# Layer-norm sums taken on GpSimd in the middle stage, statistics one pair ahead, W by output columns, in a three-stage metaformer kernel

### Which function is being tuned?

```python
x = x + conv(ln_c(x), cheb, W1, W2, W3, bs, Vs, U1, U2, U3, be, Ve, Theta)   # 16 x 1024 x 12 x 16
t = to_tokens(x)                                  # 16 x 192 tokens x 1024
m = mean(t, axis=-1); v = var(t, axis=-1)
z = (t - m) / sqrt(v + 1e-5)
base_out = z @ W_base.T + b_base                  # 1024 x 1024
logits = z @ gate_W.T + gate_b                    # 10 experts, the top 2 with softmax weights
h = einsum('bsd,erd->bser', z, lora_down) * weights[..., None]
t = t + base_out + einsum('bser,edr->bsd', h, lora_up) / 4
x = from_tokens(t)
```

### Which lines change?

In the middle stage GpSimd also accumulates, per token and partition over the eight tiles, the sum of x and the sum of squared deviations from the first tile (four more instructions a slot, nine in the last slot of a batch, one or two in the first two); they go to a scratch. The feed-forward stage loads these two sums, and no longer reduces x, squares, or reduces the squares; mean and variance of pair `g + 1` are taken in the step of pair `g`, in a PSUM bank of their own for the variance. The centring of the next pair moves ahead of the copy of `hwt`. GpSimd multiplies `z` before it adds residuals, ScalarE's order follows. W is loaded in eight tiles of output columns, each row piece of 512 B, and a base product waits for its own tile. The relu output has one buffer in place of two, and the last two pairs come out of the loop.

```diff
+    st_d = nc.dram_tensor("stat_scratch", (B, P, 2, C), f32).ap()
...
+        hold = rsb("hold", [P, 8 * C])
+        x2t = hold[:, 0:2 * C].rearrange("p (h c) -> p h c", h=2)
+        stat = hold[:, 2 * C:4 * C].rearrange("p (h c) -> p h c", h=2)
+        ref, sd, sdd, sq1 = (hold[:, i * C:(i + 1) * C] for i in range(4, 8))
+        eight = rsb("eight", [P, 2])
...
+        STAT = 32
+        stat_at = [0, 1, 3, 7, 11, 15, 19, 23]
+        def stat_ops(pool, s_stat, base, j, stored):
+            n = [base + stat_at[j]]
+            def link(ins):
+                n[0] = n[0] + 1
+                ins.then_inc(s_stat, 1)
+                pool.wait_ge(s_stat, n[0])
+            xt_ = x2t[:, j % 2]
+            c8 = eight[:, 0:1].broadcast_to([P, C])
+            if j == 0:
+                link(nc.gpsimd.tensor_tensor(ref[:, :], xt_, eight[:, 1:2].broadcast_to([P, C]), ALU.mult))
+                return
+            if j == 1:
+                link(nc.gpsimd.tensor_tensor(sd[:, :], xt_, ref[:, :], ALU.subtract))
+                link(nc.gpsimd.tensor_tensor(sdd[:, :], sd[:, :], sd[:, :], ALU.mult))
+                return
+            link(nc.gpsimd.tensor_tensor(sq1[:, :], xt_, ref[:, :], ALU.subtract))
+            link(nc.gpsimd.tensor_tensor(sd[:, :], sd[:, :], sq1[:, :], ALU.add))
+            link(nc.gpsimd.tensor_tensor(sq1[:, :], sq1[:, :], sq1[:, :], ALU.mult))
+            link(nc.gpsimd.tensor_tensor(sdd[:, :], sdd[:, :], sq1[:, :], ALU.add))
+            if j == NT - 1:
+                link(nc.gpsimd.tensor_tensor(ref[:, :], ref[:, :], c8, ALU.mult))
+                link(nc.gpsimd.tensor_tensor(sdd[:, :], sdd[:, :], c8, ALU.mult))
+                link(nc.gpsimd.tensor_tensor(sq1[:, :], sd[:, :], sd[:, :], ALU.mult))
+                wait(pool, *stored)
+                link(nc.gpsimd.tensor_tensor(stat[:, 0], ref[:, :], sd[:, :], ALU.add))
+                link(nc.gpsimd.tensor_tensor(stat[:, 1], sdd[:, :], sq1[:, :], ALU.subtract))
...
+                            if j == 2 and not (isinstance(b, int) and b == 0):
+                                wait(sp, s_stat, STAT * b)
+                                sp.dma_start(st_d[b - 1], stat[:, :, :]).then_inc(s_sst, 16)
...
+                            nc.gpsimd.tensor_tensor(x2t[:, j % 2], conv[:, :], xres[:, j % 2], ALU.add).then_inc(s_x2, 1)
+                        def stats(b, j):
+                            wait(pool, s_x2, 8 * b + j + 1)
+                            stat_ops(pool, s_stat, STAT * b, j, (s_sst, 16 * b))
...
                             if not last:
                                 sig_low(b + (j + 1) // NT, (j + 1) % NT)
                             if not first:
                                 add(b - (j == 0), (j - 1) % NT)
+                                stats(b - (j == 0), (j - 1) % NT)
...
-                            wait(act, s_x2, n - 1)
...
+                            wait(act, s_x2, n)
+                            nc.scalar.activation(conv[:, :], p_d[:, j % 2, 0:C], ACT.Relu,
...
+                    def load_st(g):
+                        for i in range(2):
+                            sp.dma_start(st3[:, i].rearrange("p (q c) -> p q c", q=2), st_g[g, :, i]).then_inc(s["stl"], 16)
+                    load_st(0)
...
+                    for t in range(NT):
+                        sp.dma_start(wst[:, t], wt_c[:, :, t * P:(t + 1) * P]).then_inc(s_w[t], 16)
+                        if t == 1:
+                            sp.wait_ge(s["de"], 3)
+                            load_st(1)
                     sp.dma_start(bcol[:, :], a["up"][LK].rearrange("(t p) -> p t", p=P), allow_slow_non_contiguous=True).then_inc(s["bc"], 16)
...
+                            if t == 3 and ahead:
+                                wait(sp, s["de"], 3 * g + 6)
+                                load_st(g + 2)
...
+                    stat_ops(pool, s["stat"], -stat_at[NT - 1], NT - 1, (s["stat"], 0))
...
                         if g is not None:
                             wait(pool, s["newt"], NEWTON * g + NEWTON)
...
+                            wait(pool, s["xc"], g + 1)
                             for h in range(2):
                                 lo, hi = z_part(g, h)
                                 nc.gpsimd.tensor_tensor(zc[:, lo:hi], zc[:, lo:hi], ng3[:, :].unsqueeze(1).broadcast_to([P, hi - lo, TOK]),
                                                         ALU.mult).then_inc(s["z"], 1)
                         if pg is not None:
-                            for t in range(4, NT):
+                            for t in range(NT):
...
+                    def stats(g):
+                        dve.wait_ge(s["mean"], g + 1)
+                        nc.vector.scalar_tensor_tensor(de3[:, :], st3[:, 0], 0.125, p_m[:, 0:TOK], ALU.mult, ALU.subtract).then_inc(s["de"], 1)
+                        dve.wait_ge(s["de"], 3 * g + 1)
+                        nc.vector.scalar_tensor_tensor(sq3[:, :], de3[:, :], 64.0, de3[:, :], ALU.mult, ALU.mult).then_inc(s["de"], 1)
+                        dve.wait_ge(s["de"], 3 * g + 2)
+                        nc.vector.tensor_tensor(sq3[:, :], sq3[:, :], st3[:, 1], ALU.add).then_inc(s["de"], 1)
+                    def newton(g):
+                        dve.wait_ge(s["var"], g + 1)
+                        newton_rsqrt(dve, p_v[:, 0:TOK], 0.125, nv3[:, :], nb3[:, :], ng3[:, :], nh3[:, :], s["newt"], NEWTON * g, 1e-5)
+                    def centre(g, par):
+                        dve.wait_ge(s_x3[par], 16 * NT * ((g - par) // 2) + 16 * NT if isinstance(g, int) else 8 * NT * (g - par) + 16 * NT)
+                        dve.wait_ge(s["mean"], g + 1)
+                        wait(dve, s["zl"], 2 * g)
+                        wait(dve, s["zh"], 2 * g)
+                        nc.vector.tensor_tensor(zc[:, :, :], x3[:, par], p_m[:, 0:TOK].unsqueeze(1).broadcast_to([P, NT, TOK]),
+                                                ALU.subtract).then_inc(s["xc"], 1)
                     def step(g, par, pg):
                         peeled = isinstance(g, int) and g == 0
...
-                            nc.vector.tensor_reduce(sums3[:, :], x3[:, par].rearrange("p t c -> p c t"), AX.X, ALU.add).then_inc(s["sum"], 1)
+                        second = isinstance(g, int) and g == 1
+                        nxt = following(g)
+                        if peeled:
+                            stats(0)
+                            prepare()
+                            newton(0)
...
+                            if second:
+                                w_low(4, 6)
+                            elif g is not None:
+                                centre(g, par)
                             dve.wait_ge(s["hwtr"], pg + 1)
                             wait(dve, s["o"], 8 * pg)
                             nc.vector.tensor_copy(hwt[:, :], p_h[:, 0:TOK]).then_inc(s["hwt"], 1)
                         if g is None:
                             return
...
+                        if peeled or second:
+                            centre(g, par)
                         if peeled:
-                            w_low(0, 3)
-                        dve.wait_ge(s["sq"], g + 1)
-                        wait(dve, s["var"], g)
-                        nc.vector.tensor_reduce(sqs3[:, :], sq3[:, :, :].rearrange("p t c -> p c t"), AX.X, ALU.add).then_inc(s["sqs"], 1)
-                        dve.wait_ge(s["var"], g + 1)
-                        newton_rsqrt(dve, p_m[:, 0:TOK], 1.0, nv3[:, :], nb3[:, :], ng3[:, :], nh3[:, :], s["newt"], NEWTON * g, 1e-5)
-                        if peeled:
+                            dve.wait_ge(s["xc"], 1)
                             nc.vector.tensor_tensor(zc[:, 4:NT], zc[:, 4:NT], ng3[:, :].unsqueeze(1).broadcast_to([P, NT - 4, TOK]),
                                                     ALU.mult).then_inc(s["z0"], 1)
+                        if second:
+                            w_low(6, NT)
+                        if nxt is not None:
+                            stats(nxt)
+                        if peeled:
+                            w_low(0, 2)
                         for h in range(2):
                             dve.wait_ge(s["zh"], 2 * g + h + 1)
                             nc.vector.scalar_tensor_tensor(zx[:, par, 1, 4 * h:4 * h + 4], zc[:, 4 * h:4 * h + 4], Z_UP,
                                                            zx[:, par, 0, 4 * h:4 * h + 4], ALU.mult, ALU.subtract).then_inc(s["zl"], 1)
                         if peeled:
-                            w_low(3, NT)
-
-                    prepare()
+                            w_low(2, 4)
+                        if nxt is not None:
+                            newton(nxt)
                     pairs(dve, step)
...
+                            w_high(0, 2)
                             z_high(0)
                             z_high(1)
+                            w_high(2, NT)
+                            act.wait_ge(s["bc"], 16)
```

(138 more changed lines are left out.)

80 lines of the change are left out of this document (22 added, 58 removed).

### Where does the old version spend its time?

One profiled execution on the slowest core, in us unless ns is written; L12 is line 12 of the kernel. 1 busy time (PEld: TensorE's weight loads), 2 busy tenths in 40 slices (PEclk: granted clock), 3 DMA queues, 4 the chain that ended last, 5 costly groups with the idle time before them and its releaser, 6 DMA issues. The chain is left out here.

```text
span 3229.1 us, 57668 instructions
## 1 busy us (share of the span) xinstructions
PE 2966.2 (92%) x22216; PEld 1991.3 (62%) x22216; DVE 2033.3 (63%) x2679; ACT 1336.6 (41%) x1668; POOL 606.4 (19%) x445
## 2 busy tenths in 40 slices
PE   5899969999999999999999999999999999377778
PEld 4566646666666666666666666666666666244445
DVE  3777756665666666666666666666666666566654
ACT  3666634443434444444444444444444444212121
POOL 2232311111111111111111111111111111024233
PEclk9899989999999999999999999999999999689899
DMA  6444441212121211212121221211121220312221
GB/s 231 176 145 152 142 147 43 69 48 66 48 66 49 66 54 60 78 39 75 39 75 40 75 69 48 67 48 66 48 66 43 72 78 24 105 40 64 61 71 39
DMA packets 155325, 241.53 MB, mean 75 GB/s; under 512 B 17958, under 2 KB 100006, under 8 KB 154734
## 3 DMA queue, kind: packets, MB, share of 16 engines
q1 hardware_dynamic: 152366, 216.98, 20.8%
q0 software_dynamic: 2752, 21.34, 1.7%
HBM read 172.20 MB, written 66.06 MB: 74 GB/s over the span
## 5 line engine op out<-in xcount | busy, mean ns | idle before, releaser
L984 PE MATMUL p_b<-vt_split,sig 128*128 128x512 f16 x6144 | 1354.1, 380 | 4.4 <-POOL sig L822 4.4
L984 PEld LDWEIGHTS p_b<-vt_split,sig 128*128 128x128 f16 x6144 | 603.0, 98 | 706.3 <-issue 9.4
L1011 PEld LDWEIGHTS p_d<-y_split,p_split 128*128 128x128 f16 x9216 | 766.7, 98 | 34.3 <-issue 4.0
L1011 PE MATMUL p_d<-y_split,p_split 128*128 128x192 f16 x9216 | 784.1, 246 | 3.8 <-DVE p_split L867 3.8
L867 DVE TENSOR_TENSOR p_split<-p_k,p_split 128x1024 f16<-128x1024 f32 x384 | 595.8, 1577 | 72.3 <-ACT p_split L920 72.3
L857 DVE SCALAR_TENSOR_TENSOR p_k<-cheb,fac,p_c 128x1024 f32<-128x1024 f32 x384 | 478.6, 1274 | 8.3 <-PE p_c L994 8.3
L927 ACT ACTIVATE e_t<-p_b,nmx,fac 128x1024 f32<-128x1024 f32 x128 | 154.2, 1205 | 695.0 <-DVE nmx L876 695.0
L847 DVE SCALAR_TENSOR_TENSOR z<-p_a,fac,bs_tile 128x512 f32<-128x512 f32 x256 | 180.4, 747 | 405.9 <-PE p_a L972 400.4
L920 ACT ACTIVATE p_split<-p_k 128x1024 f16<-128x1024 f32 x384 | 389.8, 1046 | 24.2 <-DVE p_k L857 7.7
L822 POOL TENSOR_TENSOR sig<-z,sig 128x1024 f16<-128x1024 f32 x128 | 272.7, 2130 | 673.8 <-ACT sig L914 673.8
L828 POOL TENSOR_TENSOR x_tile<-conv,x_res 128x192 f32<-128x192 f32 x128 | 76.0, 594 | 1299.2 <-ACT conv L935 1299.2
(11 more groups left out here) (181 smaller groups left out, 2000.1 us busy)
## 6 DMA issues: line engine op xcount, KB each, us to landing
bs_tile<-in_bs SPq DMA_DIRECT2D x128, 512.0 KB, 3.6
y_scratch<-yt SPq DMA_DIRECT2D x128, 288.0 KB, 2.1
y_split<-y_scratch SPq DMA_DIRECT2D x128, 288.0 KB, 4.5
xf<-in_x SPq DMA_DIRECT2D x16, 768.0 KB, 5.0
cheb<-in_cheb POOLq DMA_DIRECT2D x3, 4096.0 KB, 23.2
x_res<-in_x SPq DMA_DIRECT2D x128, 96.0 KB, 2.0
x_scratch<-x_tile SPq DMA_DIRECT2D x128, 96.0 KB, 1.6
x<-x_scratch SPq DMA_DIRECT2D x64, 192.0 KB, 3.3
```

The lines of the kernel that those rows point to most:

```text
L984: last = nc.tensor.matmul(p_b[:, 512 * c:512 * c + 512], sig[:, j % 2, w, t], vt[:, m, t, 512 * c:512 * c + 512], start=(t == 0 and w == 0 ...
L1011: last = nc.tensor.matmul(p_d[:, j % 2, 0:C], pkx[:, w, k, t], yx[:, t, m, k * C:(k + 1) * C], start=(t == 0 and k == 0 and w == 0 and m = ...
```

### What were the times without the change?

| | |
|---|---|
| median of 3 runs (lowest to highest) | 3227.92 us (3227.87 to 3231.72) |
| the profiled execution: its own time, its span | 3230.76 us, 3229.1 us |
| busy: PE, DVE, ACT, POOL | 2966.2 (92%), 2033.3 (63%), 1336.6 (41%), 606.4 (19%) us |
| middle stage, 400 to 2400 us: PE busy, clock | 1947.18 of 2000 us, 0.99 |
| feed-forward stage | from about 2780 us to the end |

### Did it help?

New time over old: 0.9603, so faster.

| | before | after |
|---|---|---|
| median (lowest to highest) | 3227.89 us (3223.56 to 3231.72, 4 runs) | 3101.28 us (3099.79 to 3102.03, 4 runs) |
| ratio, with its 95% interval | 1 | 0.9603 (0.9588 to 0.9619) |
| span of the profiled execution | 3229.1 us | 3098.1 us |

What follows compares the result with a forecast made beforehand. A feed-forward pair was held by TensorE's waits for statistics made in the same step, and would become TensorE bound. 3228 - 98 (pairs) - 12 (start) + 5 (middle stage) + 5 (branches, code) = 3128, taken as 3130 us, range 3110 to 3165.

Steps and rivals of the forecast that it cites:

- The term for the start: Start of the feed-forward stage: waiting for one tile of W, statistics only loaded, brings the first base product some 12 us forward.
- the reason given for the pair: Feed-forward pair: mean and variance asked for a pair early, so TensorE's 10.8 us of waits a pair go.
- The allowances of 5 and 5 us: Added time: 5 us for last slots of batches overlapping splits in the middle stage, 5 for branches and code at peeled steps.
- That a pair would become bound by TensorE, at 37 us: Feed-forward pair: 51 less 10.8 of waits less some 3 us from a steadier clock; seven intervals give 98 us.
- The strongest way to a slower time: Middle stage: GpSimd's statistics stretch VectorE's splits, 1.8 us over 128 slots, 230 us, so 3360 us; slower had chance 0.05.
- Its first step: Middle stage: statistics running longer than 0.59 us each stretch the splits by 2 us a slot, 0.9 beyond the slack.
- Its second step: Middle stage: GpSimd's own subtraction is pushed later, costing as much again as the 0.9 us a slot.

### Why was the prediction wrong: right in direction and in the bound, too small in size?

Forecast were 3130 us, 3110 to 3165, faster with 0.93. Measured were 3101.28 us: faster, but 29 us below the forecast and 9 us below its range. The main cause of the outcome is the pair of the feed-forward stage, 50.6 us on average before and 35.75 after (354.2 and 250.3 us over seven): 103.9 of the 131.0 us between the two traces. The rest is 22.4 us of an earlier start and 5.4 us of the first stage, which the change doesn't touch. Two steps of the prediction failed. The term for the start was too small, 12 us against 22.4, since it priced one wait and not the chain in front of it. And the reason given for the pair, statistics asked for a pair ahead, names the smaller part of its gain. The allowances of 5 and 5 us, which did not come, make up nearly all of the rest.

**That a pair would become bound by TensorE, at 37 us (right, 1.4 us too high).** It was 35.62 us in the loop, with TensorE busy all of it. The estimate took 10.8 us of waits and 3 us for the clock from 51. TensorE's idle time was 11.3 (51.0 less 39.7), and the clock's share was 4.1: TensorE was busy 39.7 us at a mean granted clock of 0.87 before, in part at the lower of its two levels (1.2 of 2.4 GHz: 0.50 from 3049.0 to 3051.2, behind a wait of 6.9 us), and 35.6 at 1.00 after. 98 us were forecast for seven intervals, 103.9 measured. The Trainium skill ("TensorE: Matmul & The Clock Gate", What's actually happening) says that the clock follows how busy TensorE has recently been; the rows at 0.87 with gaps and 1.00 without agree.

**Why it was freed: "nothing TensorE waits for is made in the same step" (the reason was the smaller half).** With the sums loaded but mean, variance and Newton steps back in the step in which they are used, the kernel took 3133.2 us, 0.9707 of the time before, and a pair 39.8 us. So 11.3 us of the 15.5 came without being a pair ahead (51.1 to 39.8), and being one pair ahead, with the order that goes with it, gave the other 4.2 (to 35.6). What bound the kernel before, read from its chain of waits, was a chain closed over one pair in 51.4 us: x lands, is summed (5.3 us), waits 5.3 us from the mean on behind a base product and a copy on VectorE, is centred (3.4), squared (2.8), summed again (5.4), then variance, nine Newton steps, z on GpSimd, residual adds, and only then can the next x land. The change opens it in two places: the sums are loaded, and the centring moves ahead of that copy. How the 11.3 us split between these two is open, since no run has the one without the other. TensorE's waits of 10.8 us were its shadow. VectorE's load was not it: two unused reductions, put back off the chain, left the time of the changed kernel at 3102.5 us with VectorE busy 33.7 of 36 us, while one of them put on the chain of the 39.8 us kernel made that 44.4 us and 3160.5 us in all. The Trainium skill ("Perfetto Trace Analysis", Identifying the Most-Contended Engine and Optimization Strategy) advises to take the engine with the highest occupancy and to find what its gaps wait for. Here the second half led to the gain; VectorE's occupancy, higher after the dead work than before the change, had nothing to say.

**12 us at the start, from waiting for one tile of W (the term that was most mis-sized).** The first base product came 22.4 us earlier after the last residual add, 39.5 in place of 61.9. Waiting for one tile of W explains little of it: in the changed kernel W loaded by rows again and waited for in full costs 4 us, and ScalarE's wait for the bias column, put back, 3.1. The two traces say what the rest is. Before, the Newton steps of pair 0 ended at 2821.8, 45.7 us after the last residual add, behind the sum of x, ScalarE's wait for the bias column to 2801.98, the square, and its sum. After, they end at 2791.0, 19.5 us after it, before x is even centred, since they need only the loaded sums. That is some 26 us gained, of which 3.7 go again: from there to the first base product it takes 19.9 us in place of 16.2, as the centring now stands behind the Newton steps. The prediction read the row that ended last, the wait for W, and not the chain in front of it. If the 4 and the 3.1 us add up, 15 us are left for what the loaded sums took out. Part of these may still be W's and the bias column's: before, the square began 7.7 us after the centring had ended (2797.4 to 2805.1), because ScalarE waited for the column until 2801.98 and then made three high parts of W first. The changed kernel has no square, so putting either back into it does not show this cost.

**5 us in the middle stage, and 5 for branches and code (neither shows).** First to last residual add took 2270.7 us before and 2271.4 after. With GpSimd's statistics doubled this stretch took 2265.6 us and the kernel 3100.3, 0.9617 of the time before beside it (0.9600 to 0.9633) against 0.9603 for the change (0.9588 to 0.9619). No stretch of the trace has the 5 us for branches and code either.

**The strongest way to a slower time, 3360 us by stretched splits (did not come; half of its mechanism exists).** Its first step, that the statistics stretch the splits by 2 us, does not hold: two splits took 3.44 us beside GpSimd's 2.13 us subtraction, but beside statistics operations of 0.59 us each they took 2.76, and GpSimd waited. Its second step, that the subtraction is pushed later and stretches them, is real: with the statistics doubled, two splits took 4.47 us in some slots, where the subtraction began beside them, and ended 0.1 us before TensorE's product. With the single statistics GpSimd is done in time, and in most slots the splits took 3.44 to 3.45 us as before. The Trainium skill ("SBUF — State Buffer", SBUF: two separate sides) says that VectorE, in an operation with two SBUF inputs, and GpSimd, in one that reads SBUF, take a shared pair of ports by turns, each for a whole instruction, and the one that comes second blocks. These numbers agree: a split loses at most the instruction that it stands behind, about 2 us of the 2.13 where it met it early (4.47 less 2.46 for two splits alone), 1.0 where it met it late, and under 0.6 of a short one.

The sum: 10.4 us at the start, 5.9 in the pairs, 4.3 in the middle stage and 5 for branches make 25.6 us. With the 5.4 us of the first stage, less the 4.4 by which the two spans differ more than the medians, that is the 26.6 us by which the drop of 126.6 exceeded the 100 of the sum; the forecast had been rounded up by 2 more.

### What carries over to other kernels?

Where stages are staggered, follow the chain of waits once round, from a place to the same place one period later: its length is the period. Work put on it is paid nearly in full (4.5 of 5.5 us here), work taken off it is gained until another chain or the busiest engine sets the period, and work beside it can cost nothing (10.8 us of VectorE here). A link can also be an instruction that only stands ahead in an engine's order, as the copy of `hwt` did. Do the same for the start of a stage, link by link, and don't price it by the wait that ended last. An accumulation that a later stage needs may be free where the data is at hand anyway and an engine idles, as the sums were on GpSimd here; twice as much of it left parts of the middle stage without slack.

### What did the runs show of the hardware?

GpSimd took 0.51 to 0.59 us for a 128x192 f32 operation, and up to 1.6 us where one met a VectorE split. A VectorE split of 1.23 us lost under 0.6 us to such an operation and up to 1.9 us to GpSimd's 2.13 us subtraction (3.15 us at most). The first stage, with the same code, ended between 497.1 and 510.5 us in eight executions (first residual add), which is as large as the scatter of the whole times before (3219.84 to 3233.37 us): differences of some 5 us in this kernel can't be told from one execution.
